# Context statistics two groups ahead and three groups' weighted matrices built in the first experts' stage

### What does this kernel compute?

```python
    x = x + _L0_xcond_ref(_layernorm(x), cond_1024, ctx_1024, ...)
    x = x + _L0_ffn_ref(_layernorm(x), L0_ffn_w_router, L0_ffn_w_fc, L0_ffn_w_gate, L0_ffn_w_proj)
    x = x + _L1_xcond_ref(cond_1024, ctx_1024, _layernorm(x), ...)
    x = x + _L1_ffn_ref(_layernorm(x), ...)

    # _L0_ffn_ref: experts and collection
    gg = jnp.einsum('enc,ech->enh', expert_inputs, w_gate)
    h = jnp.einsum('enc,ech->enh', expert_inputs, w_fc)
    h = jax.nn.silu(gg) * h
    o = jnp.einsum('enh,ehc->enc', h, w_proj)
    y = jax.vmap(_collect)(expert_outputs, indices, positions, top_k_probs)   # sum of top-2 weight * expert row

    # _L1_xcond_ref: the context first
    x_in = _ln(x, lnkv_g, lnkv_b)      # x is the context here
    k = x_in @ wk + bk
    v = x_in @ wv + bv
```

### Which lines change?

VectorE takes the statistics of context groups 0 and 1 ahead of the experts' loop and those of group p + 2 right behind the product of turn p. In turns 0 to 5 it also builds two tiles of the weighted matrices of groups 0 to 2 into a region `ahead` (the place where V comes to lie later). ScalarE scales a context group behind the SiLU. The column of ones in V is written by GpSimd once the third group of `ahead` is transposed. The collection's loop is written out; VectorE builds groups 3 to 7 there, each ahead of the addition of the group three before it.

```diff
@@ -281,6 +281,8 @@
         LAST = 8
         KINDS = "K" * NG + "N" * NG + ("A" * NG + "M" * NG) * ITERS + "F" * NG
         ITEMS = len(KINDS)
+        AHEAD = 3
+        ahead = R7[:, 0:AHEAD * 512]
         COUNTED = {"NAMF": ("z_stats", "z_rstd", "z_z"), "KAMF": ("z_turned", "z_zT"),
                    "K": ("kv", "v_kept", "kq_kept"), "N": ("noise_turned", "w_high", "w_high_kept", "w_low_kept"),
                    "A": ("attn_logits", "attn_max", "attn_exp", "attn", "updated", "updated_kept"),
@@ -474,7 +476,6 @@
             phase_end(pool, 4)
             phase_end(pool, 5)
 
-            own(pool.memset(V[:, :, C:C + 1], 1.0))
             for n in range(NG):
                 js = slice(n * TPG, (n + 1) * TPG)
                 pool.wait_ge(S("ctx_stats"), n + 1)
@@ -490,6 +491,8 @@
                                  OT[:, :, ds(n * 8, 4), :]).then_inc(S("outs_staged"), 1)
             steps(pool, own, [(stage_outs, 0)], 0)
 
+            after(pool, "weights_turned", AHEAD - 1)
+            pool.memset(V[:, :, C:C + 1], 1.0).then_inc(S("ones"), 1)
             pool.wait_ge(s_cond, 16)
 
             def condition(k, n, u):
@@ -622,6 +625,18 @@
             steps(dve, own, [(places, 0), (keep_hi, 1)], 8)
             phase_end(dve, 5)
 
+            def ctx_stats(n):
+                u = n % 2
+                for q in range(TPG):
+                    own.do(dve.bn_stats(bnx[:, u * TPG + q], ctxk[:, n * TPG + q]))
+                own.sync()
+                for q in range(TPG):
+                    last = dve.bn_aggr(mvx[:, n * TPG + q], bnx[:, u * TPG + q])
+                last.then_inc(S("ctx_stats"), 1)
+
+            dve.wait_ge(s_ctxk, 16)
+            ctx_stats(0)
+            ctx_stats(1)
             for p in range(E0 // 2):
                 u = p % 2
                 dve.wait_ge(S("fc"), p + 1)
@@ -629,24 +644,27 @@
                 if p >= 2:
                     dve.wait_ge(S("down"), 2 * (p - 1))
                 tt(ring[1][u][:], ring[0][u][:], bank[2 + u][:], ALU.mult).then_inc(S("gated"), 1)
+                if p + 2 < NG:
+                    ctx_stats(p + 2)
+                for j in range(2 * p, min(2 * p + 2, AHEAD * TPG)):
+                    cs, ws = slice(j % TPG * C, (j % TPG + 1) * C), slice(j * C, (j + 1) * C)
+                    own.do(tsc(ahead[:, ws], iota[:], sc1[:, j:j + 1], m1[:, j:j + 1], ALU.is_equal, ALU.mult))
+                    own.do(tsc(ring[2][0][:, cs], iota[:], sc2[:, j:j + 1], m2[:, j:j + 1], ALU.is_equal, ALU.mult))
+                    if j % TPG == TPG - 1:
+                        ws = slice(j // TPG * 512, (j // TPG + 1) * 512)
+                        own.sync()
+                        tt(ahead[:, ws], ahead[:, ws], ring[2][0][:], ALU.add)
                 dve.wait_ge(S("down"), 2 * p + 1)
                 dve.tensor_copy(OT[:, 2 * p], bank[4 + 2 * u][:].rearrange("p (b s) -> p b s", s=CAP))\
                     .then_inc(S("out_even"), 1)
-                if p == 0:
-                    dve.wait_ge(s_ctxk, 16)
-                for q in range(TPG):
-                    own.do(dve.bn_stats(bnx[:, u * TPG + q], ctxk[:, p * TPG + q]))
-                own.sync()
-                for q in range(TPG):
-                    last = dve.bn_aggr(mvx[:, p * TPG + q], bnx[:, u * TPG + q])
-                last.then_inc(S("ctx_stats"), 1)
             phase_end(dve, 6)
 
             prime(dve, "weights", "x_added", "v_kept", "noise_turned", "w_high", "z_stats", "attn_max", "attn", "updated_kept",
                   "mlp_added", "p_stats", "p_turned", "zT_high")
 
             def weights(n, u):
-                after(dve, "weights_turned", n - 2)
+                if n >= AHEAD + 2:
+                    after(dve, "weights_turned", n - 2)
                 for q in range(TPG):
                     j = n * TPG + q
                     cs = slice(q * C, (q + 1) * C)
@@ -658,7 +676,10 @@
             def add_collected(n, u):
                 after(dve, "collected", n)
                 tt(group(X, n), group(X, n), bank4(6 + u), ALU.add).then_inc(S("x_added"), 1)
-            steps(dve, own, [(weights, 0), (add_collected, 2)], 16)
+            for n in range(NG):
+                if n + AHEAD < NG:
+                    weights(n + AHEAD, (n + AHEAD) % 2)
+                add_collected(n, n % 2)
 
             def z_stats(k, n, u):
                 kind = KINDS[k]
@@ -864,16 +885,14 @@
 
             for p in range(E0 // 2):
                 u = p % 2
-                if p:
-                    scale_ctx(p - 1)
                 act.wait_ge(S("gate"), p + 1)
                 if p >= 2:
                     act.wait_ge(S("gated"), p - 1)
                 act.activation(ring[0][u][:], bank[u][:], ACT.Silu).then_inc(S("silu"), 1)
+                scale_ctx(p)
                 act.wait_ge(S("down"), 2 * p + 2)
                 act.activation(OT[:, 2 * p + 1], bank[5 + 2 * u][:].rearrange("p (b s) -> p b s", s=CAP), ACT.Copy)\
                     .then_inc(S("out_odd"), 1)
-            scale_ctx(NG - 1)
             phase_end(act, 6)
 
             prime(act, "weights_T", "outs_lo", "outs_hi", "outs_staged_hi", "z_z", "z_zT", "kq_kept", "w_high_kept",
@@ -1067,10 +1086,12 @@
                   "mlp")
 
             def turn_collect(n, u):
-                after(pe, "weights", n)
+                if n >= AHEAD:
+                    after(pe, "weights", n - AHEAD)
                 after(pe, "weights_T", n - 2)
                 for q in range(TPG):
-                    last = pe.transpose(bank[u][:, q * C:(q + 1) * C], ring[0][u][:, q * C:(q + 1) * C], ident[:])
+                    w = ahead[:, n * 512:(n + 1) * 512] if n < AHEAD else ring[0][u][:]
+                    last = pe.transpose(bank[u][:, q * C:(q + 1) * C], w[:, q * C:(q + 1) * C], ident[:])
                 last.then_inc(S("weights_turned"), 1)
                 after(pe, "outs_staged", n)
                 after(pe, "outs_staged_hi", n)
@@ -1092,9 +1113,15 @@
                     last = mm(bank[6 + u][r * NS:(r + 1) * NS, q * C:(q + 1) * C], ring[2][u][:, b * NS:(b + 1) * NS],
                               outs(u, r)[:, q * C:(q + 1) * C], start=True, stop=True)
                 last.then_inc(S("collected"), 1)
-            steps(pe, own, [(turn_collect, 0), (collect, 1)], 0)
+            for n in range(NG + 1):
+                if n < NG:
+                    turn_collect(n, n % 2)
+                if n:
+                    collect(n - 1, (n - 1) % 2)
 
             after(pe, "x_added", NG - 1)
+
+            pe.wait_ge(S("ones"), 1)
 
             def z_turn(k, n, u):
                 if KINDS[k] != "K":
```

### What did one profiled run look like?

How to read it: one execution, slowest core, us unless ns; L and a number is a source line. 1 busy time by engine, 2 the same in 40 slices (tenths; PEclk the granted TensorE clock), 3 DMA queues, 4 the chain that set the end, 5 groups by cost and what they waited for, 6 DMA issues and landing times.

```text
span 1290.4 us, 32747 instructions
## 1 busy us (share of the span) xinstructions
PE 1018.2 (79%) x10207; PEld 804.8 (62%) x10207; DVE 817.6 (63%) x3173; ACT 557.6 (43%) x1662; POOL 569.8 (44%) x1124
## 2 busy tenths in 40 slices
PE   2799999999999886665475376666756999999997
PEld 1777777677777666541054254545445888888886
DVE  7655555555555547673388898999984555555554
ACT  5533333333333334352355687878864222222221
POOL 4199877777777614101116848485792000000000
PEclk9855555555555556557688587787866999999999
DMA  4000000000000000100030000000000000000001
GB/s 171 1 1 0 0 0 0 0 0 0 0 0 0 0 25 25 65 1 0 13 151 1 1 2 1 2 1 2 1 1 1 1 0 0 0 0 0 0 0 65
DMA packets 2869, 17.12 MB, mean 13 GB/s; under 512 B 896, under 2 KB 1024, under 8 KB 1920
## 3 DMA queue, kind: packets, MB, share of 16 engines
q1 hardware_dynamic: 2816, 16.52, 3.3%
HBM read 14.42 MB, written 2.10 MB: 13 GB/s over the span
## 4 chain that ended last, share of the span: by engine, by line
PE 26%; DVE 12%; POOL 8%; issue 3%; ACT 1%; DVEq 0%; POOLq 0%; ACTq 0%
PE bank L1183 14%; PE bank L1176 9%; DVE bn L428 2%; DVE R L720 2%; POOL rs L441 2%; POOL rs L512 1%; POOL ring L521 1%; DVE mv L432 1%; DVE ring L708 1%; POOL nm L439 1%; POOL ve L440 1%; PE bank L1107 1%; DVE attn_top L697 1%; DVE ring L685 1%; POOL ve L511 0%
## 5 line engine op out<-in xcount | busy, mean ns | idle before, releaser
L1183 PE MATMUL bank<-zT_high_,weights_halves 128*128 x512 | 165.0, 404 | 11.0 <-ACTq L305 11.0
L968 ACT ACTIVATE ring<-bank 128x512 f32<-128x512 f32 x128 | 76.6, 599 | 220.3 <-PE bank L1183 220.3
L1626 PE MATMUL bank<-awb,W1B 128*128 128x4 f16 x4096 | 150.2, 167 | 0.5 <-DVE awb L1492 0.5
L1626 PEld LDWEIGHTS bank<-awb,W1B 128*128 128x128 f16 x4096 | 131.1, 105 | 24.3 <-issue 21.7
L1567 ACT ACTIVATE h<-bank,b_h 128x32 f32<-128x32 f32 x128 | 36.7, 287 | 232.9 <-PE bank L1641 232.9
L782 DVE TENSOR_TENSOR ring<-ring,bank 128x512 f32<-128x512 f32 x128 | 88.1, 688 | 72.4 <-ACT ring L968 37.9
L1176 PEld LDWEIGHTS bank<-W1B,ring 128*128 128x128 f32 x1024 | 122.9, 192 | 4.3
L1176 PE MATMUL bank<-W1B,ring 128*128 128x128 f32 x1024 | 123.3, 275 | 0.0
L1495 DVE TENSOR_REDUCE nmax<-bank 32x1 f32<-32x64 f32 x128 | 27.2, 212 | 133.9 <-PE bank L1647 133.9
L770 DVE SCALAR_TENSOR_TENSOR X<-bank,R,X 128x128 f32 x256 | 72.1, 344 | 62.1 <-PE bank L1176 62.1
L1183 PEld LDWEIGHTS bank<-zT_high_,weights_halves 128*128 128x128 f32 x512 | 92.9, 190 | 28.0 <-issue 11.1
(11 more groups left out here) (348 smaller groups left out, 2401.3 us busy)
## 6 DMA issues: line engine op xcount, KB each, us to landing
X<-x_dram SPq DMA_DIRECT2D x4, 512.0 KB, 5.9
R<-ctxT_dram SPq DMA_DIRECT2D x1, 2048.0 KB, 12.8
R<-ctx_tok_dram SPq DMA_DIRECT2D x1, 2048.0 KB, 8.0
R<-condb_dram SPq DMA_DIRECT2D x1, 2048.0 KB, 8.8
W1B<-wgu_dram SPq DMA_DIRECT2D x1, 2048.0 KB, 13.3
out_dram<-X SPq DMA_DIRECT2D x1, 2048.0 KB, 6.3
W1B<-wgf_dram SPq DMA_DIRECT2D x1, 1024.0 KB, 5.3
W1B<-wdn_dram SPq DMA_DIRECT2D x1, 1024.0 KB, 15.2
```

Source lines behind the costliest of these rows:

```text
L968: act.activation(ring[f][e % 2][:], bank[f][:], ACT.Silu).then_inc(S("ffn_silu"), 1)
L1183: last = mm(ps, wgu2[w_][:, e, at:at + P], zT2[z_][:, ds(n * 512, 512)], start=(i == 0), stop=(i == 2))
L1626: last = mm(psC[g][:, 4 * p:4 * p + 4], EWp[i][:, g * (BG // 2) + p, :], awb[g][:, 2 * p:2 * p + 2, :].rearrange("p b k -> p (b k)"), star ...
```

### How long did it take before?

| | |
|---|---|
| median of 3 runs | 1292.93 us (1292.37 to 1293.51) |
| the profiled execution's own time | 1292.31 us |
| its span in the trace | 1290.4 us |
| mean granted TensorE clock | 0.724 of full speed |
| busy: PE, DVE, ACT, POOL | 1018.2, 817.6, 557.6, 569.8 us |

### What was expected?

It took a ring of waits to bound the experts' stage and VectorE the collection: 1292.9 - 26 (experts' stage) - 9 (collection) = 1258 us, between 1248 and 1268.

### Did it help?

Change in run time: -3.1%.

The changed kernel takes 1252.88 us (median of 4 runs, 1250.62 to 1254.62) against 1292.65 us before (4 runs): 39.8 us less, a ratio of 0.9693 with a 95% interval of 0.9674 to 0.9711. The forecast was 1258 us, between 1248 and 1268.

A forecast was written before the change was run, and what follows sets the result against it.

The forecast's parts named there:

- A ring of waits sets the pace: First experts' stage: no engine is full; waits between engines set one turn of about 8.0 us per pair of experts.
- 4.6 us of each turn: Experts' stage: time from the context's statistics to the next product, through root and scaling, which the change takes out.
- the 4.0 that stay: Experts' stage, remaining ring: product 0.69, down matmuls 2.08, a copy and the SiLU of about 0.6 each: 4.0 us.
- I count 4.6 a turn: 62.9 becomes 37, 26 us less: First experts' stage: each shortened turn takes 4.6 us, so the stage falls from 62.9 to 37 us.
- VectorE's 4.1 with half a microsecond for semaphores: Experts' stage: VectorE's 2.5 us a pair plus added matrices makes 4.1, or 4.6 with semaphores.
- 4.2 for TensorE: Experts' stage: TensorE wants 33.84 / 8 = 4.2 us a pair at the present clock of 0.69.
- half a group of weighted matrices in six pairs: Experts' stage: VectorE's added work; a group costs 3.1 us, eight comparisons at 0.30 each and a sum of 0.69.
- priced 0.30 us: Collection's VectorE time used to size one comparison: (30.37 - 16 x 0.69) / 64 = 0.30 us.
- about 9 us come off: Collection: three groups built earlier take 9.3 us from VectorE; about 9 come off before matmuls and ScalarE bind.
- The 26 and 9 us: Predicted savings: 26 us in the first experts' stage, 9 us in the collection.
- nothing to be given back behind: After the collection: both transfers started at the stage's end start earlier with it, so no saving is lost later.
- This milder rival: Experts' stage: TensorE stays at its low clock with 5.5 us a turn, giving 1267 us; no chance of its own given.

### Why the time fell as it did

The main cause is that the context's layer norm left a ring of waits in the experts' stage. Before, each turn of two experts ran product, down matmuls, copy, statistics, GpSimd's root, ScalarE's scaling, SiLU, next product, 7.9 us on average. With statistics two groups early and the scaling behind the SiLU, and nothing else changed, a turn took 3.12 us and the kernel 1256.2 us: 36.1 us less than before, where the whole change gives 39.8.

The 7.9 us divide by two runs. With TensorE kept busy by extra matmuls a turn of the old order took 7.09 us: 0.8 is the price of the lower clock, which was 0.72 over the old turns with their waits and 1.00 in that run from the second turn on. From 7.09 to 3.12, both at 1.00, 4.0 us is the chain of statistics, root and scaling itself. With the statistics early, the scaling is the lesser part of it: the whole change with the scaling put back ahead of the SiLU takes 4.27 us a turn, 1.15 above 3.12, and 1258.9 us. What the scaling's place gives with the statistics left late was not run and stays open.

The prediction, step by step:

- "A ring of waits sets the pace", with 4.6 us of each turn passing through work that the experts don't need: right in kind, and 4.0 at a full clock. The 4.6 reach to the next product and so hold the SiLU, which stands in the 4.0 that stay as well; the two add up to 8.6 for a turn of 8.0.
- "I count 4.6 a turn: 62.9 becomes 37, 26 us less": this is the step that failed, a term that was mis-sized. The seven turns and the tail behind the last product, up to the next phase's first staging copy, gave 32.9 us (28.1 and 4.8). The 4.6 was VectorE's 4.1 with half a microsecond for semaphores, and it was charged eight times. The five turns with matrices that follow the first took 3.83 us each on average, and VectorE was busy for 18.86 of their 19.14 us, so the half microsecond isn't there. The one turn without matrices took 3.11, and the tail, charged as a whole turn, 3.38. Two bounds below the 4.6 were too high as well, 4.0 for the ring and 4.2 for TensorE: they took the old clock of 0.69 as given, although the change removes the waits before which it stood low. In those five turns the clock is 1.00; the down matmuls take 1.13 us instead of 2.08, the ring without the matrices takes 3.12, and TensorE's down, gate and up matmuls together 3.07.
- "half a group of weighted matrices in six pairs" for VectorE, 4.1 a pair: right that VectorE then sets the turn, 3.39 us where it only makes comparisons and about 4.12 where it also adds up a finished group. A comparison was priced 0.30 us from the whole of the collection, which holds some that GpSimd held up (one of 1.36 us); in the turns they follow one another at 0.26.
- "about 9 us come off" in the collection: 6.8 did. VectorE's busy time there fell by 8.7 us, from 30.37 to 21.70, but its idle time rose by 1.9, from 4.50 to 6.37. In its order the fifth group's matrices stand behind the first addition to X, and there it waited 2.93 us for TensorE's first product; over that head of the collection TensorE's clock was 0.60. That this order costs the difference is read from the trace; no run changes it. One addition of GpSimd, 1.26 us, falls on a comparison of VectorE, which takes 1.38 us for 0.34. The kernel before has the same collision (1.36 us), so it alone doesn't explain the shortfall; but in the changed kernel TensorE goes on at its low clock behind it. With that addition held back the collection took another 2.16 us less, 1.57 of them behind its first addition to X.
- The 26 and 9 us are shares of the two stages, and not what the two halves of the change are worth. The context's half (statistics early, scaling behind the SiLU) gives 36.1 us alone, the matrices alone 8.1, because the old ring had room for them; beside the short ring they cost 4.6 us in the turns (27.25 against 22.69), get 0.8 back in the tail and 7.2 in the collection, 3.3 net in the medians.
- "nothing to be given back behind": so it was, 612.32 and 612.29 us from the first transposition of the context to the end.
- The rivals that it named: VectorE's new work did come to set the turn, but at 3.39 to 4.13 us and not at 8, and its comparisons beside GpSimd's root took their usual 0.34. TensorE did not stay at its low clock in the turns (the granted clock was 0.97 over the seven). This milder rival, 5.5 us a turn, comes to 1265 us by the prediction's own sum, not 1267.

The total was 5 us short of the measured gain because the mis-sized turn and tail (7 us too little) outweighed the collection (2 us too much). That the two errors have opposite signs is luck.

### What carries over to other kernels?

Look for work in a ring of waits that its members don't need. Here the statistics of a layer norm, placed behind a copy, held up three other engines, and taking them two groups earlier cost nothing, since their data was there. Size the shortened ring with the durations at the clock that it may have, and not only with those of the waiting one (2.08 and 1.13 us for the same down matmuls here). Work that is free in a slow ring's gaps has a price once the ring is short (0 and 4.6 us here), so weigh two such changes together.

### What did the runs show of the hardware?

VectorE's comparisons (128x128, float32, SBUF to SBUF) usually took 0.34 us. Two that began together with a GpSimd operation on 128x512 ended only 0.08 us behind it: 1.38 us beside an addition of 1.26, 0.77 beside a copy of 0.67. With the addition held back, the comparison at that place took 0.34 again. GpSimd's root on 128x4 held up none: while it ran for 1.04 us the comparisons beside it took their usual 0.34.

```profile
600.62 1.04 POOL L483 TENSOR_TENSOR rsx<-sdx,mhalf 128x4 f32<-128x4 f32 x1
600.62 0.34 DVE L651 TENSOR_SCALAR R<-iota,rt 128x128 f32<-128x128 f32 x1
...
600.88 0.34 DVE L652 TENSOR_SCALAR ring<-iota,rt 128x128 f32<-128x128 f32 x1
```

The Trainium skill, SBUF — State Buffer, section "SBUF: two separate sides", has VectorE and GpSimd share a pair of ports by an exclusive lock: of a GpSimd instruction and a VectorE instruction that uses the pair (in a 2-port mode, or with two SBUF inputs), the one that starts first holds it for its whole length and the other waits. The long operations agree with a lock held for the whole length (1.38 us beside 1.26); the root, 1.04 us beside comparisons of 0.34, does not, and here the measurement decides. That the delay comes from ports is the skill's reading; the rows show the delay alone.
